# First attention rewritten feature-major, with the first routing inside its steps

## The chip, the core and the metric

The kernel runs on one core of a Trainium2 chip. The core has five engines with an instruction stream each: TensorE (PE in the profile, with its weight loads as PEld) multiplies matrices from SBUF into PSUM, VectorE (DVE) and GpSimd (POOL) work elementwise, ScalarE (ACT) evaluates functions and copies out of PSUM, and SyncE (SP) issues transfers between HBM and SBUF. An engine takes its own instructions in the order written and waits at semaphores for the others. The metric is the device time of one execution in microseconds (us); the median of several runs stands for a kernel.

## The reference

Two layers, x of 16 sequences with 512 tokens of 256 features, float32. Shortened:

```python
x = x + attn_a(layernorm(x), ...)      # first layer
x = x + ffn(layernorm(x), Wg, w1, w2)
x = x + attn_b(layernorm(x), ...)      # second layer
x = x + ffn(layernorm(x), Wg, w1, w2)

def attn_a(x, wq, bq, wk, bk, wv, bv, wo, bo):   # 16 heads of 16 features
    scores = einsum('bhid,bhjd->bhij', q, k) / sqrt(16)
    mask = (abs(i - j) <= 2) | (i == 0) | (j == 0)
    scores = where(mask, scores, -1e9) + pos_bias(i - j)
    scores = where(scores < 0, -1e9, scores)
    return einsum('bhij,bhjd->bhid', softmax(scores), v) @ wo.T + bo

def ffn(x, Wg, w1, w2):                # 16 experts, 512 places each
    gate = softmax(x @ Wg); idx = argmax(gate)
    loc = (cumsum(onehot(idx)) - 1) at idx
    out = relu(x[places of e] @ w1[e]) @ w2[e]   # tokens with loc >= 512 give 0
    return out[idx, loc] * gate[idx]
```

A token of attn_a so attends to at most five neighbours and to token 0; token 0 attends to all. Where all scores of a token are below zero, the softmax is uniform and the answer is the mean of v.

## The kernel before

There are four stages, one after the other, with a barrier of all engines between them. `stage_a` is the first attention with its layer norm; it writes x1 to HBM. `stage_moe` named "m" routes the 8192 tokens (64 tiles of 128) to experts, scatters them as rows to HBM and runs the experts into x2. `stage_b` is the second attention, and `stage_moe` named "n" the second feed-forward. Buffers carry the stage's letter in the profile (a_, m_, b_, n_).

`stage_a` holds tokens on the partitions. It works through 8 chunks of 8 tiles, `chunk(c)` on each engine. PE transposes a tile and multiplies it with the three projections (L514); ACT copies the results out of PSUM. DVE multiplies q with k of each of the five neighbour offsets over 128x2048 elements (L408), sums each head's 16 products (L409), makes softmax weights (L420 to L432), and multiplies v by them offset by offset (L438) and adds these up (L440). POOL takes the products with token 0 and the mean and one offset (L243 to L262) and adds the residual (L232). PE then transposes and adds the two partial sums (L542) and multiplies with wo (L551). Row 0 of each sequence comes after the last chunk in a tail of its own (L464 to L493).

The first part of `stage_moe` is the routing: per chunk of 8 tiles, SP reads x1 (`chunk_in`) and writes it to x2 (`chunk_out`), DVE does the layer norm's statistics (L874), `choose` (L888 to L895) and `settle_places` (L900 to L916), PE the logits (L1020) and the counts (L1030), ACT the exponentials, POOL the scatter to `rows` (L779). `weights_in` of the first two experts is issued during the routing; `tokens_in` waits for the scatter (L734). The experts then follow, PE alternating between L1070 and L1079.

All orders are written by hand: each engine's program is a list of calls, and the semaphores between them are explicit. No scheduler is involved.

## Time and profile before

| | us |
|---|---|
| median of 3 runs (lowest to highest) | 3196.31 (3192.68 to 3197.04) |
| profiled execution | 3198.28 |
| its span in the profile | 3196.4 |
| stage a, to the first transfer of the next stage | 827.5 |
| routing of "m" | 134.4 |
| experts of "m" | 477.2 |
| second attention | 1154.4 |
| stage "n" | 602.9 |

The stages are stretches of the span; each ends where the next one's first transfer is issued. The span is 1.9 us shorter than the profiled execution's own time. Busy time counts an engine's instructions, not its waits; PE's granted clock is given as a share of full speed, so that 0.50 is 1.2 GHz and 1.00 is 2.4 GHz.

### The profile page before, as it was taken

What the parts mean: (1) busy time and instruction counts of PE and PEld (TensorE: products, weight loads), DVE (VectorE), ACT (ScalarE), POOL (GpSimd) and SP (SyncE); (2) the same over time, 40 slices, a digit from 0 to 9 for tenths busy, and PEclk for the clock granted to TensorE, in tenths of its full rate; (3) what the DMA queues carried; (4) which work ended last, traced back from release to release, by engine and by line L of the source; (5) the groups of instructions that cost most, each with busy time, mean ns of one, the idle gap of its engine ahead of it and who ended that gap; (6) DMA issues with size and microseconds to landing.
All of it is one profiled execution on the core that took longest, in us unless ns stands there. A gap on an engine that the chain in (4) does not pass through costs nothing. (4 is left out here: it accounts for less than half of the span.)

```text
span 3196.4 us, 38289 instructions
## 1 busy us (share of the span) xinstructions
PE 2526.8 (79%) x14108; PEld 1708.2 (53%) x14125; DVE 1744.6 (55%) x3288; ACT 882.3 (28%) x1566; POOL 972.5 (30%) x542
## 2 busy tenths in 40 slices
PE   1856665543558999985699999999998866999998
PEld 1544443332555666662356666666665555566666
DVE  6499999997452222217356665665665435222221
ACT  0232222220351011101034444444443445101110
POOL 0156666664161111110323234233232016111111
PEclk6987788876759999997689999999999965999999
DMA  3000000000662233314755665566566054223331
GB/s 143 1 0 27 27 26 33 33 28 25 242 232 96 92 108 115 118 53 135 121 90 109 99 102 101 110 102 103 107 100 101 28 200 175 94 94 105 110 115 47
DMA packets 221389, 299.48 MB, mean 94 GB/s; under 512 B 20573, under 2 KB 195709, under 8 KB 218186
## 3 DMA queue, kind: packets, MB, share of 16 engines
q1 hardware_dynamic: 202122, 253.54, 32.2%
q0 software_dynamic: 12448, 32.64, 2.8%
q10 hardware_dynamic: 6688, 11.54, 1.0%
q8 instruction: 84, 1.38, 0.2%
q14 instruction: 47, 0.39, 0.0%
HBM read 197.09 MB, written 101.07 MB: 93 GB/s over the span
## 5 line engine op out<-in xcount | busy, mean ns | idle before, releaser
L1561 DVE TENSOR_REDUCE b_mneg<-b_p_s 128x1 f32<-128x512 f32 (+3 forms) x1024 | 416.8, 484 | 36.1 <-PE b_p_s L1735 36.1
L1433 ACT ACTIVATE b_pt<-b_p_t 128x512 f32<-128x512 f32 (+1 forms) x512 | 340.2, 703 | 290.4 <-PE b_p_t L1747 290.2
L1734 PE MATMUL b_p_s<-b_ks,b_qs 96*128 96x512 bf16 (+3 forms) x1024 | 242.5, 312 | 21.5 <-DMA b_ks<-parts 19.9
L1746 PE MATMUL b_p_t<-b_qs,b_ks 99*128 99x512 bf16 (+3 forms) x1024 | 233.3, 302 | 21.7 <-DVE b_xr L1523 13.9
L542 PE MATMUL a_p_c<-a_ident,a_grp 128*128 128x128 f32 x512 | 81.1, 314 | 214.2 <-DVE a_grp L440 214.2
L1079 PE MATMUL n_p_y<-n_w,n_hT 128*128 128x256 f32 x1024 | 225.0, 380 | 1.6 <-issue 1.0
L1079 PE MATMUL m_p_y<-m_w,m_hT 128*128 128x256 f32 x1024 | 225.0, 380 | 1.5 <-issue 0.8
L1070 PE MATMUL n_p_h<-n_xeT,n_w 128*128 128x512 f32 x512 | 224.3, 596 | 0.9 <-DVE n_xeT L964 0.9
L1070 PE MATMUL m_p_h<-m_xeT,m_w 128*128 128x512 f32 x512 | 224.0, 596 | 0.9 <-DVE m_xeT L964 0.9
L1079 PEld LDWEIGHTS n_p_y<-n_w,n_hT 128*128 128x128 f32 x1024 | 193.2, 190 | 30.9 <-issue 5.3
L1079 PEld LDWEIGHTS m_p_y<-m_w,m_hT 128*128 128x128 f32 x1024 | 193.2, 190 | 30.9 <-issue 5.3
L542 PEld LDWEIGHTS a_p_c<-a_ident,a_grp 128*128 128x128 f32 x512 | 74.9, 227 | 223.3 <-issue 137.8
L1735 PE MATMUL b_p_s<-b_mask_s,b_ident_b 128*128 128x128 bf16 x1024 | 193.1, 226 | 0.0
L789 POOL DMA_INDIRECT out_x<-n_ye,n_dest x64 | 63.0, 984 | 409.7 <-DVE n_ye L979 403.0
L1747 PE MATMUL b_p_t<-b_mask_t,b_ident_b 128*128 128x128 bf16 x1024 | 186.6, 220 | 0.0
L791 POOL DMA_INDIRECT x<-m_ye,m_dest x64 | 61.4, 959 | 410.8 <-DVE m_ye L979 406.7
L1339 POOL TENSOR_TENSOR b_qp<-b_qf,b_qp 128x2048 bf16<-128x2048 f32 x16 | 65.2, 4074 | 341.7 <-ACT b_qp L1410 341.7
L1758 PE MATMUL b_p_p<-b_pt,b_vg 128*32 128x512 f32 (+3 forms) x2048 | 157.1, 448 | 15.2 <-ACT b_pt L1433 15.2
L1346 POOL COPY b_vg<-b_va 128x272 f32<-128x272 f32 x64 | 28.0, 438 | 460.7 <-PE b_p_p L1758 460.7
L1070 PEld LDWEIGHTS n_p_h<-n_xeT,n_w 128*128 128x128 f32 x512 | 98.0, 192 | 117.9 <-issue 117.2
L1070 PEld LDWEIGHTS m_p_h<-m_xeT,m_w 128*128 128x128 f32 x512 | 97.8, 191 | 117.7 <-issue 117.0
L1746 PEld LDWEIGHTS b_p_t<-b_qs,b_ks 99*128 99x128 bf16 x1024 | 100.2, 98 | 101.6 <-ACT b_pt L1433 34.8
(414 smaller groups left out, 4884.4 us busy)
## 6 DMA issues: line engine op xcount, KB each, us to landing
m_w<-in_L_ffn_w SPq DMA_DIRECT2D x32, 1024.0 KB, 8.6
n_w<-in_L_ffn_w SPq DMA_DIRECT2D x32, 1024.0 KB, 8.4
parts<-b_qp SPq DMA_DIRECT2D x16, 1536.0 KB, 6.1
b_qs<-parts SPq DMA_DIRECT2D x192, 128.0 KB, 4.6
b_ks<-parts SPq DMA_DIRECT2D x192, 128.0 KB, 7.4
rows<-m_ye ACTq DMA_DIRECT2D x16, 520.0 KB, 16.1
m_xe<-rows SPq DMA_DIRECT2D x16, 520.0 KB, 3.5
n_xe<-rows SPq DMA_DIRECT2D x16, 520.0 KB, 3.5
```

What stands on the lines that cost most here:

```text
L542: last = mm(p_c[:, i % 2, k * P:(k + 1) * P], grp[g][:, i, k * P:(k + 1) * P], ident[:, :], start=g == 0, stop=g == 1)
L789: dma = pool.indirect_dma_start(out[:, :], at, ye[:, par, c, :], None, bounds_check=N_TOK - 1, oob_is_err=False)
L1070: last = mm(p_h[:, j % 2, :], w1_s[:, par, c, j * P:(j + 1) * P], xeT[:, c, :], start=c == 0, stop=c == DC - 1)
L1079: last = mm(p_y[:, c % 2, 0:D], hT[:, j, c * P:(c + 1) * P], w2_s[:, par, j, :], start=j == 0, stop=j == FC - 1)
L1339: ch.then(pool.tensor_tensor(flat(qp[:, 1, :, :]), flat(qf[:, :, :]), flat(qp[:, 0, :, :]), ALU.subtract))
L1433: nc.scalar.activation(pt[:, g, lo:hi], p_t[:, :, :].rearrange("p a n -> p (a n)")[:, lo:hi], ACT.Exp).then_inc(exp_ev, 1)
L1561: red = lambda i, src: V.tensor_reduce(to(i), src, AX.X, ALU.max, negate=True)
L1734: mm(p_s[:, m, lo:hi], query(i), keys(i), start=True, stop=False, skip_group_check=True)
L1735: last = mm(p_s[:, m, hi - P:hi], ident_b[:, :], mask_s[:, :], start=False, stop=True, skip_group_check=True)
L1746: mm(p_t[:, bank, lo:lo + SEQ - j * P], key(j), queries(j), start=True, stop=False, skip_group_check=True)
L1747: last = mm(p_t[:, bank, lo:lo + P], ident_b[:, :], mask_t[:, :], start=False, stop=True, skip_group_check=True)
L1758: last = mm(p_p[g * GW:(g + 1) * GW, 0, b * P:SEQ], vg[:, b, g, :], pt[:, g, SPAN[b]:SPAN[b] + SEQ - b * P], start=b == 0, stop=b == BT - ...
```

## The change

`stage_a` is rewritten with features on the partitions: two halves (c) of 128 features, all 512 tokens of a sequence along the free axis. It takes one sequence (a batch, b) per step, in `for s in range(NB + 5)` with NB = 16, so 21 steps; in step s the projections of batch s, the softmax and most of the context of s - 1, the output product of s - 2, and the layer norm, the logits, the choice and the scatter of s - 3 to s - 5 stand beside each other.

In a step, DVE multiplies the queries in PSUM with five shifted windows of the keys at once (`products`, twice 2560 elements); ACT makes the products with token 0. PE sums the features of a head with 32-column products (`scores`), to 128 rows of 16 heads and 8 pieces of 64 tokens. The softmax then has 64 tokens times 6 or 7 slots in a row. PE spreads the weights over the features again (`broad`, four phases of half and piece parity, each of four products with 32 rows), DVE multiplies them with v (`context`, 1280 elements and 256 for row 0), ACT scales them with v of token 0 and with the mean, and POOL adds the seven slots (`sums`, per half 1024, 1024, 512 and 512 elements). PE multiplies with wo (`answers_`) and DVE adds the residual into `pay`, from which SP writes straight to x2; x1 no longer exists. `stage_moe` "m" becomes `stage_experts`, which issues tokens and weights of the first two experts after the barrier. The tables `taken` and `spare` live outside both. `stage_b` and "n" are as before.

```diff
--- before.py
+++ after.py
...
-def stage_a(nc, x, wq, bq, wk, bk, wv, bv, wo, bo, band_bias, first_bias, out):
...
+def stage_a(nc, x, wq, bq, wk, bk, wv, bv, wo, bo, tab, wg, tok, rows, out, taken, spare):
...
+            def sums(b, c):
+                pool.wait_ge(pv_act, 4 * b + 2 * c + 2)
+                wait(pool, o_ps, 2 * b)
+                ch.then(pool.tensor_tensor(pv[:, c, 0:2, :], pv[:, c, 0:2, :], pv[:, c, 2:4, :], ALU.add))
+                ch.then(pool.tensor_tensor(pv[:, c, 0:2, :], pv[:, c, 0:2, :], pv[:, c, 4:6, :], ALU.add))
+                ch.then(pool.tensor_tensor(pv[:, c, 0, :], pv[:, c, 0, :], pv[:, c, 1, :], ALU.add))
+                pool.tensor_tensor(cT[:, c, :], pv[:, c, 0, :], pv[:, c, 6, :], ALU.add).then_inc(ctx_ok, 1)
...
+            for s in range(NB + 5):
+                if live(s - 2):
+                    sums(s - 2, 1)
+                if live(s - 5):
+                    scatter(s - 5)
+                if live(s - 1):
+                    sums(s - 1, 0)
...
+            def broad(b, f):
+                c, u = phases[f]
+                act.wait_ge(pv_dve, 4 * b + f + 1)
+                act.wait_ge(v_ok, 2 * b + 2)
+                for s, scale in ((S_FIRST, vT[:, b % 2, c, REACH:REACH + 1]), (S_MEAN, vsum[:, b % 2, c:c + 1])):
+                    last = A(by_piece(pv[:, c, s, :])[:, :, u, :], p_b[:, :, s * PT:(s + 1) * PT], ACT.Copy, scale=scale)
+                last.then_inc(pv_act, 1)
...
+            def products(b, c):
+                dve.wait_ge(first_ok, 2 * b + c + 1)
+                wait(dve, s_ps, b)
+                V.tensor_tensor(prod[:, c, 0:OFF, :], p_w[:, c, :].unsqueeze(1).to_broadcast([P, OFF, SEQ]),
+                                window(kT[:, c, :], 0, [[1, OFF], [1, SEQ]]), ALU.mult).then_inc(prod_ok, 1)
+            def context(b, f):
+                c, u = phases[f]
+                dve.wait_ge(pb_ps, 4 * b + f + 1)
+                dve.wait_ge(v_ok, 2 * b + 2)
+                wait(dve, ctx_ok, 2 * (b - 1) + c + 1)
+                v = vT[:, b % 2, c, :]
+                V.tensor_tensor(pv[:, c, 0:OFF, :].rearrange("p o (j u t) -> p j u o t", u=2, t=PT)[:, :, u],
+                                p_b[:, :, 0:OFF * PT].rearrange("p j (o t) -> p j o t", t=PT),
+                                window(v, u * PT, [[2 * PT, JG], [1, OFF], [1, PT]]), ALU.mult)
+                V.scalar_tensor_tensor(junk[:, :, :], p_b[:, :, S_ROW * PT:], 1.0, window(v, REACH + u * PT, [[2 * PT, JG], [1, PT]]),
+                                       ALU.mult, ALU.mult, accum_out=r0[:, b % 2, c, u:u + 1]).then_inc(pv_dve, 1)
+            def first_token(b):
+                dve.wait_ge(pv_dve, 4 * b + 4)
+                dve.wait_ge(ctx_ok, 2 * b + 2)
+                V.tensor_tensor(cT[:, :, 0:1], r0[:, b % 2, :, 0:1], r0[:, b % 2, :, 1:2], ALU.add).then_inc(c0_ok, 1)
...
+            def scores(b):
...
+            def weights(b):
+                dve.wait_ge(e_out, b + 1)
+                ch.then(V.scalar_tensor_tensor(flat(e6), flat(s7[:, 0:OFF + 1, :]), 0.0, flat(e6), ALU.is_ge, ALU.mult))
+                ch.then(V.tensor_reduce(one(den), over(e6[:, :, :]), AX.X, ALU.add))
+                ch.then(V.scalar_tensor_tensor(den, pT[:, S_MEAN, :], float(SEQ), den, ALU.mult, ALU.add))
+                ch.then(V.reciprocal(den, den))
+                ch.mark(V.tensor_tensor(pT[:, 0:OFF + 1, :], e6[:, :, :], each(den), ALU.mult))
...
+            def residual(b, i):
+                dve.wait_ge(o_ps, 2 * b + i + 1)
+                rows_ = pay[:, BT * b + 2 * i:BT * b + 2 * i + 2, 0:D]
+                V.tensor_tensor(rows_, p_o[:, :].rearrange("p (t n) -> p t n", t=2), rows_, ALU.add).then_inc(x1_ok, 1)
+                dve.wait_ge(x1_ok, 2 * b + i + 1)
+                for t in range(2 * i, 2 * i + 2):
+                    ch.mark(V.bn_stats(bn2[:, t, :], pay[:, BT * b + t, 0:D]))
...
+            for s in range(NB + 5):
+                if live(s - 2):
+                    context(s - 2, 3)
+                if live(s - 1):
+                    scores(s - 1)
+                if live(s - 5):
+                    settle_places(s - 5)
+                if live(s - 1):
+                    row_max(s - 1)
+                if live(s + 1):
+                    scales1(s + 1)
+                if live(s - 3):
+                    scales2(s - 3)
+                if live(s - 1):
+                    row_parts(s - 1)
+                    weights(s - 1)
+                    row_weights(s - 1)
+                if live(s - 4):
+                    choose(s - 4)
+                if live(s - 2):
+                    first_token(s - 2)
+                if live(s - 1):
+                    context(s - 1, 0)
+                if live(s):
+                    products(s, 0)
+                if live(s - 2):
+                    residual(s - 2, 0)
+                if live(s - 1):
+                    context(s - 1, 1)
+                if live(s):
+                    products(s, 1)
+                if live(s - 2):
+                    residual(s - 2, 1)
+                if live(s - 1):
+                    context(s - 1, 2)
+                if live(s + 2):
+                    statistics1(s + 2)
+                if live(s - 2):
+                    statistics2(s - 2)
...
+            def values(b, c):
+                pe.wait_ge(k_ok, 2 * b + DC - c)
+                project(2 * D, c).then_inc(v_ps, 1)
...
+            def scores(b, c):
+                if c == 0:
+                    pe.wait_ge(row_ok, b + 1)
+                    wait(pe, p_ok, b)
+                pe.wait_ge(prod_ok, 2 * b + c + 1)
+                for u in range(2):
+                    n = 2 * c + u
+                    for j in range(JG):
+                        tokens = slice((2 * j + u) * PT, (2 * j + u + 1) * PT)
+                        last = mm(p_s[32 * j:32 * j + 32, 0:(OFF + 2) * PT], sel_s[:, n * 32:(n + 1) * 32], prod[:, c, :, tokens],
+                                  start=n == 0, stop=n == 3, skip_group_check=True)
+                if c == DC - 1:
+                    last.then_inc(s_ps, 1)
...
+            def broad(b, f):
+                c, u = phases[f]
+                pe.wait_ge(p_ok, b + 1)
+                wait(pe, pv_act, 4 * b + f)
+                for j in range(JG):
+                    at = slice(32 * j, 32 * j + 32)
+                    last = mm(p_b[:, j, :], sel_p[at, f * P:(f + 1) * P], pT[at, :, :].rearrange("p o t -> p (o t)"), start=True, stop=True)
+                last.then_inc(pb_ps, 1)
...
+            def answers_(b, i):
+                if i == 0:
+                    pe.wait_ge(c0_ok, b + 1)
+                    wait(pe, hot_ok, b - 1)
+                wait(pe, x1_ok, 2 * b + i)
...
+def stage_experts(nc, name, w1, w2, rows, out, taken, spare, skip):
...
+            for par in range(2):
+                tokens_in(par, par)
+            for par in range(2):
+                weights_in(par, par)
...
-    x1, x3 = dram("x1", (N_TOK, D)), dram("x3", (N_TOK, D))
+    x3 = dram("x3", (N_TOK, D))
     x2 = dram("x2", (2 * N_TOK, D))
     rows = dram("rows", (2 * N_TOK, PAY))
     parts = dram("parts", (2, 3, 4, P, SEQ), BF16)
-    tok, band_bias, first_bias = tables
-    stage_a(nc, rows_of(x), *a, band_bias, first_bias, x1)
-    stage_moe(nc, "m", x1, *ffn, tok, rows, x2, zero_rows=True, skip=False)
+    tok, attn = tables
+    wg, w1, w2 = ffn
+    with nc.sbuf_tensor("taken", [P, EXPERTS, ET], F32) as taken, nc.sbuf_tensor("spare", [P, 2, EXPERTS, ET], F32) as spare:
+        stage_a(nc, rows_of(x), *a, attn, wg, tok, rows, x2, taken, spare)
+        stage_experts(nc, "m", w1, w2, rows, x2, taken, spare, skip=False)
```

Where this puts the instructions. DVE of before, in a chunk of `stage_a` (a_prd is the buffer of products, a_e the weights, a_grp the sum); 8 tiles are in each row:

```order
L420 TENSOR_TENSOR a_s<-a_s,a_band 128x768
...
L422 TENSOR_REDUCE a_sm<-a_s 128x128
...
L426 TENSOR_TENSOR a_e<-a_s,a_sm 128x768
L428 SCALAR_TENSOR_TENSOR a_e<-a_s,a_e 128x768
...
L429 TENSOR_REDUCE a_sm<-a_e 128x128
...
L432 TENSOR_TENSOR a_e<-a_e,a_sm 128x768
...
L438 TENSOR_TENSOR a_grp<-a_xv,a_e 128x2048
...
L438 TENSOR_TENSOR a_prd<-a_xv,a_e 128x2048
...
L440 TENSOR_TENSOR a_grp<-a_grp,a_prd 128x2048
...
L408 TENSOR_TENSOR a_prd<-a_qkb 128x2048
...
L409 TENSOR_REDUCE a_s<-a_prd 128x128
```

DVE of the change, one step from the end of `choose` on, and the start of the next (a_pv holds the slots of the context, a_p_b the spread weights, a_p_w the queries, a_pay the residual):

```order
L489 TENSOR_TENSOR a_cT<-a_r 128x2
L479 TENSOR_TENSOR a_pv<-a_p_b,a_vT 128x4x5x64
L482 SCALAR_TENSOR_TENSOR a_junk,a_r<-a_p_b,a_vT 128x256
L469 TENSOR_TENSOR a_prod<-a_p_w,a_kT 128x2560
L533 TENSOR_TENSOR a_pay<-a_p_o,a_pay 128x2x256
L536 BN_STATS a_bn<-a_pay 128x6 x2
...
L494 TENSOR_TENSOR a_s<-a_p_s,a_tabs 128x448
L495 TENSOR_REDUCE a_rw<-a_s 128x1
L496 TENSOR_REDUCE a_sm<-a_s 128x64
...
L500 TENSOR_TENSOR a_e<-a_s,a_sm 128x384
```

The sums of products over a head's features and over the offsets have left DVE; its products now read PSUM on one side, and scores of one batch stand behind the last context of the batch before.

DVE of before, in the routing of "m" (`stats`, then `choose`), where no attention work stands:

```order
L881 RECIPROCAL m_pay<-m_pay 128x8
L882 SCALAR_TENSOR_TENSOR m_shift<-m_pay 128x8
L888 TENSOR_REDUCE m_route<-m_p_h 128x8
L889 TENSOR_TENSOR m_ex<-m_p_h,m_route 128x128
L890 TENSOR_TENSOR m_pick<-m_p_h,m_route 128x128
L891 SCALAR_TENSOR_TENSOR m_pick<-m_pick,m_table 128x128
...
L895 CAST m_hot_b<-m_hot 128x128
L874 BN_STATS m_bn<-m_pay 128x6 x8
```

DVE of the change, `weights` and `row_weights` of batch s - 1, then `choose` of s - 4 (L551 to L558, on a_p_o) and the context of s - 1:

```order
L520 SCALAR_TENSOR_TENSOR a_e,a_rw<-a_s,a_e 128x64
L512 SCALAR_TENSOR_TENSOR a_e<-a_s,a_e 128x384
...
L516 TENSOR_TENSOR a_pT<-a_e,a_sm 128x384
...
L527 TENSOR_SCALAR a_pT<-a_e,a_rw 128x64
L551 TENSOR_REDUCE a_route<-a_p_o 128x4
L552 TENSOR_TENSOR a_ex<-a_p_o,a_route 128x64
...
L557 TENSOR_TENSOR a_hot<-a_table,a_route 128x64
L558 CAST a_hot_b<-a_hot 128x64
L489 TENSOR_TENSOR a_cT<-a_r 128x2
L479 TENSOR_TENSOR a_pv<-a_p_b,a_vT 128x4x5x64
```

The routing's rows stand between the attention's, in every step.

PE of before, in a chunk: projections of the coming tiles, then transposes and products of the ready ones:

```order
L524 MATMUL a_p_x<-a_ident,a_stg 128x128 x2
L514 MATMUL a_p_qk<-a_wT,a_xT 128x512 x2
L515 MATMUL a_p_qk<-a_bias,a_ones_bf 128x512
L514 MATMUL a_p_v<-a_wT,a_xT 128x256 x2
...
L542 MATMUL a_p_c<-a_ident,a_grp 128x128 x8
L551 MATMUL a_p_o<-a_wT,a_cT 128x256 x2
L552 MATMUL a_p_o<-a_bias,a_ones_bf 128x256
```

PE of the change, one step: keys and values (L666), row 0's maximum (L701), logits (L737), queries (L682), `broad` (L714), `answers_` (L726), `scores` (L694), transposes (L646), counts (L747):

```order
L666 MATMUL a_p_w<-a_xT,a_wT 128x512 x6
L701 MATMUL a_p_s<-a_rp,a_tabs 128x8
...
L737 MATMUL a_p_o<-a_wg,a_x2T 128x16 x8
...
L682 MATMUL a_p_w<-a_xT,a_wT 128x512 x2
L683 MATMUL a_p_w<-a_ones_bf,a_bias 128x512
L714 MATMUL a_p_b<-a_pT,a_tabs 128x512 x4
...
L726 MATMUL a_p_o<-a_wT,a_cT 128x256 x2
L727 MATMUL a_p_o<-a_bias,a_ones_bf 128x256
...
L694 MATMUL a_p_s<-a_prod,a_tabs 32x448 x8
...
L646 MATMUL a_p_w<-a_ident,a_xs 128x128 x8
...
L747 MATMUL a_p_o<-a_hot_b,a_before 128x64
```

The transposes of the answers (L542) are gone, and 32-row and 32-column products stand between the full ones.

## Rows read from the trace of the kernel before

**Rows 1.** windows: busy us (instructions) of each engine, granted clock, DMA share, GB/s.

```profile
0.00:827.50 827.50, 458.16 (x1938) 320.27 (x1955) 695.47 (x480) 179.51 (x442) 395.09 (x76) 0.78 0.09 33
...
827.50:961.90 134.40, 71.01 (x457) 66.39 (x457) 68.31 (x319) 70.59 (x110) 65.95 (x72) 0.58 0.78 284
...
961.90:1439.10 477.20, 461.27 (x1664) 306.70 (x1664) 110.76 (x240) 47.60 (x80) 61.37 (x64) 0.98 0.28 97
```

**Rows 2.** groups of 0 to 836 us: busy us, mean ns, idle before.

```profile
L438 DVE TENSOR_TENSOR a_prd<-a_xv,a_e 128x2048 f32<-128x2048 f32 x24 | 147.7, 6156 | 3.1 <-DVE a_grp L440 1.9 <-DVE a_grp L438 1.0
...
L542 PE MATMUL a_p_c<-a_ident,a_grp 128*128 128x128 f32 x512 | 81.1, 314 | 214.2 <-DVE a_grp L440 214.2
```

**Rows 3.** timeline near 776 us, POOL and DVE: start us, us, engine, line, operation.

```profile
775.88 4.49 POOL L232 TENSOR_TENSOR a_xr<-a_xr,a_ob 128x2048 f32<-128x2048 f32 x1 [22.58 <-ACT a_ob L345]
...
776.61 4.84 DVE L469 TENSOR_TENSOR a_prd<-a_s,a_r 128x1024 f32<-128x1024 f32 x1
```

**Rows 4.** timeline near 1930 us, POOL and DVE.

```profile
1929.93 4.07 POOL L1341 TENSOR_TENSOR b_qp<-b_qf,b_qp 128x2048 bf16<-128x2048 f32 x1
...
1930.40 0.42 DVE L1523 TENSOR_TENSOR b_xr<-b_p_p,b_xr 128x256 f32<-128x256 f32 x1 [10.65 <-PE b_p_p L1694]
```

**Rows 5.** groups of 1500 to 2590 us, by form, DVE.

```profile
L1504 DVE TENSOR_TENSOR b_cx<-b_ob,b_rd 128x1024 f32<-128x1024 f32 x16 | 19.6, 1225 | 0.6
...
L1503 DVE RECIPROCAL b_rd<-b_ob 128x64 f32<-128x64 f32 x16 | 8.9, 553 | 0.5
```

**Rows 6.** timeline of one routing chunk of 8 tiles, DVE.

```profile
867.69 0.28 DVE L900 TENSOR_REDUCE m_route<-m_ex 128x8 f32<-128x128 f32 x1
...
870.43 0.29 DVE L888 TENSOR_REDUCE m_route<-m_p_h 128x8 f32<-128x128 f32 x1
...
872.61 2.70 DVE L874 BATCH_NORM_STATS2 m_bn<-m_pay 128x6 f32<-128x256 f32 x8
...
876.10 0.17 DVE L615 SCALAR_TENSOR_TENSOR m_tmp<-m_tmp 128x8 f32<-128x8 f32 x1
```

**Rows 7.** the chain that ended last, expert stage of the second layer.

```profile
2757.57 13.73 PE n_p_h L1070 x32
...
2771.30 0.87 PE n_p_x L1060 x8
```

**Rows 8.** timeline of PE, second attention and first routing.

```profile
931.57 3.73 PE L1020 MATMUL m_p_h<-m_wg,m_xT 128*128 128x16 f32 x32
...
1888.64 2.36 PE L1758 MATMUL b_p_p<-b_pt,b_vg 128*32 128x512 f32 x32 [0.19 <-ACT b_pt L1433]
```

**Rows 9.** windows again, shorter stretches, columns as in rows 1.

```profile
680.00:720.00 40.00, 17.93 (x104) 15.56 (x104) 38.00 (x20) 6.81 (x17) 14.84 (x3) 0.71 0.10 34
...
897.77:901.18 3.41, 3.41 (x18) 3.41 (x18) 1.36 (x11) 2.54 (x4) 2.50 (x4) 0.50 1.06 369
...
1574.40:1604.30 29.90, 26.86 (x128) 12.31 (x128) 28.50 (x71) 0.00 (x0) 0.00 (x0) 0.50 1.03 163
```

**Rows 10.** groups of 1500 to 2590 us, by form, ACT.

```profile
L1406 ACT COPY b_xT<-b_p_t 128x1024 f32<-128x1024 f32 x16 | 16.2, 1014 | 16.9 <-PE b_p_t L1638 16.9
...
L1394 ACT ACT_TABLE_LOAD x1 | 1.3, 1283 | 0.0
```

**Rows 11.** timeline at the stage ends, all engines.

```profile
13.63 1.94 PE L504 MATMUL a_p_x<-a_ident,a_qkb 128*128 128x128 f32 x8 [13.63 <-DMA a_qkb<-in_L_attn_a_wo]
...
824.54 0.57 SPq L211 DMA_DIRECT2D x<-a_ob  x1
...
827.51 1.05 SPq L722 DMA_DIRECT2D m_pay<-x  x2
...
961.88 0.81 SPq L734 DMA_DIRECT2D m_xe<-rows  x2
...
969.45 2.90 PE L1070 MATMUL m_p_h<-m_xeT,m_w 128*128 128x512 f32 x3 [0.88 <-DVE m_xeT L964]
```

**Rows 12.** page of the profile: DMA issues, KB each, median us to landing.

```profile
m_w<-in_L_ffn_w SPq DMA_DIRECT2D x32, 1024.0 KB, 8.6
```

1098 lines of the change are left out of this document (643 added, 455 removed).

## The prediction

> **What bounds the kernel now.** I read the windows by stage first. Stage a lasts 827.5 us with DVE busy for 695.5 of them and PE for 458.2; in a steady stretch DVE is busy for 38.00 of 40 us [rows 1, 9]. So DVE bounds that stage. The groups by line name its work: one multiplication of 128x2048 is 6156 ns, there are 24 of them and as many additions; PE's transposes of the sums waited 214.2 us for DVE [rows 2]. The routing is different: in 134.4 us no engine is busy for more than 71.0, and PE's granted clock is 0.58 [rows 1]. There the chunk's chain of waits is the limit, and the change can take that time whole only where its work fits beside the attention's. The experts (PE busy 461.3 of 477.2), the second attention and stage "n" are not touched, so the question is only when the first expert's product starts; before, that is at 969.45 us [rows 11].
>
> **DVE's new step.** I price its operations by two rows: a two-input operation on 1024 elements takes 1225 ns, an operation on 128 elements 0.29 us [rows 5, 6], so 0.16 us and 1.04 ns for each element. A step of one sequence then holds: four contexts (1280 and 256 elements) 4 x 2.02 = 8.1; two products of 2560, 5.65; two residuals with 512 elements and two statistics instructions (2.70/8 = 0.34 us each [rows 6]), 2.85; scores, with two passes over about 400 elements, 2.6; weights, with three such passes and a reciprocal of 0.55 [rows 5], 2.6; row 0's small operations 1.5; statistics of the two layer norms 3.25 and their scales 0.8. The routing of eight tiles takes 2.74 us in `settle_places` and 2.18 in `choose` by the differences of the starts at 867.69, 870.43 and 872.61 [rows 6]; half-width rows bring that to 2.45 and 1.75 for four tiles. The sum is **31.6 us** for 512 tokens. Before, (827.5 + 134.4)/16 = 60.1 us went to as many.
>
> **What POOL adds to it.** When both read two operands from SBUF, DVE waits: a 1024-element addition that takes 1.23 us alone took 4.84 while POOL added, and ended at 781.45, 1.08 us after POOL's addition ended at 780.37 [rows 3]. An operation with one operand in PSUM was not delayed: 0.42 us beside POOL, as elsewhere [rows 4]. In the change contexts, products and residuals all read PSUM; scores, weights, `settle_places` and `choose` do not all, with some 16 two-input operations between SBUF tiles in a row. POOL's additions cost 4.49 us for 2048 elements, 2.2 ns each [rows 3], so each `sums` of 3072 is 6.7, some 7 us with its starts. One of the two begins as ACT finishes the last `broad`, and so beside just these operations; the other falls beside products and contexts. The lock costs nothing if POOL's additions fall into DVE's waits, and 7.5 us if DVE stands for one whole burst. I take 5, since the row shows DVE held nearly to the end of an addition, but single-input operations go through between: 36.6.
>
> **PE's new step.** A float32 product instruction shows as two records; 32 records of 512 columns take 13.73 us in the experts [rows 7], so 1.68 ns a column. Keys, values and queries, 2048 columns each, are 3.4, 3.4 and, with their bias rows, 3.9; answers 3.8; sixteen transposes, at 0.87 us for eight [rows 7], 1.7; logits, half of a 3.73 us row [rows 8], 1.9; counts and row 0, 0.9. `scores` are 16 products of 448 columns into four groups of 32 columns. The row of that form shows the groups side by side: 5120 columns in 2.36 us, where four groups at once need 1280 x 1.68 = 2.15 [rows 8]; so 3.3 here. `broad` uses four groups of 32 rows, which no row shows. If they run side by side, the 16 products are 3.4 to 3.9 us; one after the other, 16 x 512 x 1.68 = 13.7. The nearest row is the column groups', so I take 3.9. The sum is 26.2 us at full clock, 36 with the dear `broad`. Both are below DVE's 36.6, with little room in the second. Switching between full and grouped products is at most 0.21 us by the same row (2.36 less 2.15), six times in a step, 1.3 us that DVE's bound hides.
>
> The Trainium skill, page "TensorEngine Tiling (Array Packing)", section Key Properties, says that a change of tiling mode drains TensorE, which speaks against a step that switches so often. By that rule each of twelve switches could stand for a product in flight, 0.86 us, so 10 us of PE in a step; by the row it is 1.3. The row is of a form with column groups only. The same section says that tiles work independently, by which `broad` would be the cheap one; no run here shows it.
>
> ACT's step is some 18 us: eight context scalings of 256, eight copies or products of 512, two of 1024 at 1.01 us, eight normalisations of 256, and two table loads of 1.28 [rows 10]. POOL's is about 20 with four scatters. Neither bounds.
>
> **Waits that are new.** PE's logits of s - 4 wait for `settle_places` of s - 5, as they share a PSUM tile; behind them in PE's order stand row 0's sum, the queries and the first `broad`. DVE reaches the end of `settle_places` some 7 us into its step (context 2.0, scores 2.6, itself 2.45), more with POOL's additions, and PE has by then done keys and values. It idles 4 to 5 us there, and DVE's first context is late by what of this the weights and `choose` do not cover. I add 2 us, also for a granted clock below full: **38.5 us a step**. At nothing for this wait it would be 36.6, with the whole 5 uncovered 41.6.
>
> **The sum.** In before the first product comes at 13.63 us, after the weights' transfer [rows 11]; with the transposes of four matrices the first step begins near 20. It has the whole chain of one batch and no cover, 25 us by the prices above; steps 1 to 4 fill up with 27, 32, 34.5 and 36; steps 5 to 15 are 11 x 38.5 = 423.5; the last five empty with 27, 20, 8, 9 and 10. The stage ends near 672, and the barrier costs 3, as from 824.54 to 827.51 [rows 11]. Then tokens and weights come together: before, the weights were there already, and from the issue of the tokens to the first expert product it was 969.45 - 961.88 = 7.6 us. A 1024 KB weight needs 8.6 us to land [rows 12], and here stands behind tokens and beside three others, so about 11.5. The first product is at 686.5 instead of 969.45, 283 us earlier. Against the profiled execution's own 3198.28 this gives 2915.3; that execution is 2 us over the median of the runs shown, so 2913, and I say **2915 us**. Each us of a step moves this by about 15 (eleven full steps and the parts of the ramps).
>
> **Rivals.**
> - *No lock.* If POOL's additions fall where DVE reads PSUM or waits, a step is 32 to 35 us, and the time 2820 to 2865. For it: half of `sums` stands beside products. Against it: the other half starts just at the scores.
> - *PE bounds the step.* It does so if its granted clock stays low for much of it, or if `broad` or the switches are dear. A mean clock of 0.6 makes 26.2 into 43.7. For it: stage a shows 0.78 as a whole and 0.71 in a steady stretch with PE busy 17.9 of 40 us, the routing 0.58, and there and in the second attention PE worked at 0.50 while it was busy 3.41 of 3.41 and 26.86 of 29.9 us [rows 1, 9]. Against it: PE is now wanted for two thirds of the time, more than in the old stage; the experts have 0.98. A step of 42 to 50 us gives 2965 to 3090.
> - *PE bounds it so far that the kernel is slower.* Both together, a dear `broad` and 0.50 throughout, make 72 us a step, and 2915 + 15 x 33.5 = 3418. It decides from 38.5 + 283/15 = 57.4 us a step on, which is PE's 36 us at a clock below 0.63. At half clock with the cheap `broad` a step is 52.4, still below that point.
> - *Another chain in order*, through the two PSUM tiles that keys, values, queries and transposes share, or through row 0's sums: five batches in flight leave a step for each hand-over, so I find 21 us of it at most, but not every wait is in my walk. 50 to 57 us a step, 3090 to 3190.
>
> **How the numbers follow.** The forecast, 35 to 41.5 us a step, is 2865 to 2960: 0.50. No lock 0.12, PE bound 0.27, the other chain 0.05, slower 0.05; no change within 0.2% (6 us, about what a measurement can tell) 0.01. The range leaves out the two ends: 2830, within the rival without the lock, to 3040, two thirds into PE's; some 0.8 lies between. Faster by over 0.2% are all cases but the last two, 0.94; slower 0.05.
>
> **What would show it.** Right: DVE busy over 90% of a steady step of about 38 us; additions or scores of several us beside POOL's `sums`; PE waiting at L737 for DVE; first expert product near 687 us. If the four products of `broad` take some 3.4 us a phase and not 0.9, the row groups are serial. A granted clock below 0.7 in steps 5 to 15 with PE busy most of them means that PE bounds it. Wrong altogether if the step's end hangs on a semaphore that my walk does not name, or if the rates for four-dimensional views in `context` and `products` are not those of plain rows: twice the price there would be 13.7 us a step, 205 us in all.

## The result

The changed kernel takes **2905.9 us** (median; 2897.8 to 2909.5) against 3196.7 us before (3192.7 to 3199.1): a ratio of 0.909, 95% interval 0.907 to 0.911. The prediction was 2915, in a range of 2830 to 3040.

The windows by stage of the profiled execution after, which answer to [rows 1] (time, busy us with instructions of PE, PEld, DVE, ACT and POOL, granted clock, DMA share, GB/s):

```profile
0.00:665.69 665.69, 503.78 (x2433) 256.54 (x2433) 557.87 (x1373) 303.52 (x600) 305.11 (x209) 0.88 0.17 54
...
665.69:1147.41 481.72, 462.56 (x1664) 307.14 (x1664) 110.72 (x240) 47.57 (x80) 62.59 (x66) 0.98 0.30 105
...
1147.41:2293.30 1145.89, 989.09 (x7928) 629.64 (x7928) 690.92 (x1690) 465.88 (x744) 321.53 (x194) 0.95 0.55 99
```

The first attention, with the routing inside, ends at 665.69 us; before, both ended at 961.9. DVE is busy for 557.9 us of it instead of 695.5 and 68.3 in two stages. The experts lost 4.5 us (481.7 instead of 477.2), as their weights are now fetched behind the barrier:

```profile
665.69 0.82 SPq L867 DMA_DIRECT2D m_xe<-rows  x2
...
676.88 0.50 PEld L992 LDWEIGHTS m_p_h<-m_xeT,m_w 128*128 128x128 f32 x2 [4.80 <-DMA m_w<-in_L_ffn_w]
```

Tokens are asked for at 665.69, and the first expert product runs at 676.88, 11.2 us later, where [rows 11] show 7.6. It is 292.6 us earlier than before. The stages behind have no changed code; in this execution the second attention took 1145.9 us, 8.5 less than in the one shown of before, and the other three runs took 2904 to 2910 us.

A steady step, timeline of DVE (start us, us, engine, line, operation, idle before and what ended it). L489 stands once in each step, so the step is 370.44 - 332.81 = 37.63 us:

```profile
332.81 0.15 DVE L489 TENSOR_TENSOR a_cT<-a_r 128x2 f32<-128x2 f32 x1
...
335.40 1.49 DVE L479 TENSOR_TENSOR a_pv<-a_p_b,a_vT 128x1280 f32<-128x1280 f32 x1 [2.44 <-PE a_p_b L714]
...
356.37 1.77 DVE L497 TENSOR_SCALAR a_rp<-a_tabs,a_rw 128x8 f32<-128x8 f32 x1
...
358.37 2.58 DVE L500 TENSOR_TENSOR a_e<-a_s,a_sm 128x384 f32<-128x384 f32 x1
...
361.48 0.63 DVE L566 TENSOR_TENSOR a_seen<-a_seen 128x16 f32<-128x16 f32 x1
...
362.73 0.73 DVE L572 TENSOR_SCALAR a_route<-a_route 128x4 f32<-128x4 f32 x1
...
370.44 0.15 DVE L489 TENSOR_TENSOR a_cT<-a_r 128x2 f32<-128x2 f32 x1
...
373.02 1.49 DVE L479 TENSOR_TENSOR a_pv<-a_p_b,a_vT 128x1280 f32<-128x1280 f32 x1 [2.43 <-PE a_p_b L714]
```

POOL's `sums` of the second half of the features in the same step:

```profile
355.76 2.35 POOL L280 TENSOR_TENSOR a_pv<-a_pv 128x1024 f32<-128x1024 f32 x1 [3.85 <-ACT a_pv L362]
...
358.19 2.35 POOL L281 TENSOR_TENSOR a_pv<-a_pv 128x1024 f32<-128x1024 f32 x1
...
360.61 1.46 POOL L282 TENSOR_TENSOR a_pv<-a_pv 128x512 f32<-128x512 f32 x1
...
362.15 1.28 POOL L283 TENSOR_TENSOR a_cT<-a_pv 128x512 f32<-128x512 f32 x1
```

Of the four DVE rows between 356 and 364 us, three end within 0.04 us of the end of one of POOL's additions, and L500 0.41 us behind one. L497, L500, L566 and L572 take 1.77, 2.58, 0.63 and 0.73 us; in run 6 below, where POOL adds nothing at that time, they take 0.23, 0.56, 0.17 and 0.17. That is 4.6 us a step; L102 and L105 beside the other half's additions cost another 1.2. And DVE waits 2.44 us at the first context for PE's `broad` (L714). What PE did before it:

```profile
364.41 2.81 PE L737 MATMUL a_p_o<-a_wg,a_x2T 128*128 128x16 f32 x16 [4.01 <-DVE a_slot L578]
...
367.49 3.76 PE L682 MATMUL a_p_w<-a_xT,a_wT 128*128 128x512 f32 x4
...
371.60 1.34 PE L714 MATMUL a_p_b<-a_pT,a_tabs 32*128 32x512 f32 x8
...
372.87 1.98 PE L682 MATMUL a_p_w<-a_xT,a_wT 128*128 128x512 f32 x4
```

PE stood 4.01 us before the logits (L737) until DVE had settled the places of s - 5. Then four records of the queries took 3.76 us, and 1.98 in the other half of the same queries. The windows of the whole step, of that wait and of the stretch behind it tell why: the granted clock is 1.00 in the wait and 0.56 behind it, near the lower of its two levels (0.50, 1.2 GHz).

```profile
335.40:373.02 37.62, 31.09 (x152) 15.63 (x153) 34.02 (x85) 18.48 (x37) 18.61 (x12) 0.91 0.08 29
...
360.50:364.40 3.90, 0.00 (x0) 0.03 (x1) 3.59 (x16) 0.52 (x1) 2.78 (x3) 1.00 0.00 0
...
364.40:371.60 7.20, 7.19 (x23) 4.39 (x23) 5.68 (x26) 3.90 (x10) 3.90 (x4) 0.56 0.21 75
```

### The profile page after: what moved, and what is told of

Its sections match the earlier page's. It is cut to its first block and busy times, and to the rows that moved or that the text cites. A ratio compares the mean times of both kernels' runs of the same rounds, so it can differ in the third digit from the quotient of the medians.

```text
span 2896.1 us, 38206 instructions
## 1 busy us (share of the span) xinstructions
PE 2493.4 (86%) x14146; PEld 1572.7 (54%) x14146; DVE 1538.0 (53%) x3862; ACT 935.1 (32%) x1614; POOL 817.9 (28%) x605
## 5 line engine op out<-in xcount | busy, mean ns | idle before, releaser
L2109 PE MATMUL b_p_t<-b_qs,b_ks 99*128 99x512 bf16 (+3 forms) x1024 | 232.1, 301 | 21.6 <-DVE b_xr L1886 13.7
L280 POOL TENSOR_TENSOR a_pv<-a_pv 128x1024 f32<-128x1024 f32 x32 | 75.2, 2350 | 298.1 <-PE a_p_o L727 181.3
L915 ACT ACTIVATE m_hT<-m_p_h 128x512 f32<-128x512 f32 x64 | 38.2, 597 | 373.1 <-PE m_p_h L992 373.1
L1220 ACT ACTIVATE n_hT<-n_p_h 128x512 f32<-128x512 f32 x64 | 38.2, 597 | 368.8 <-PE n_p_h L1434 368.8
```

Source lines behind the costliest of these rows:

```text
L280: ch.then(pool.tensor_tensor(pv[:, c, 0:2, :], pv[:, c, 0:2, :], pv[:, c, 2:4, :], ALU.add))
L2109: mm(p_t[:, bank, lo:lo + SEQ - j * P], key(j), queries(j), start=True, stop=False, skip_group_check=True)
```

## The experiments

Each kernel was timed against the kernel before on the same chip; the chip is not the same for all of them, so the ratio (with its 95% interval) is what compares across runs. Times are medians. Experiments that leave something out say so in their expectation. Line numbers shift by a few where code was added.

**1 and 2. POOL's additions, by place.** Three of four additions of `sums` are left out, once for c = 1 (this diff), once for c = 0:

```diff
+                if c == 0:
-                ch.then(pool.tensor_tensor(pv[:, c, 0:2, :], pv[:, c, 0:2, :], pv[:, c, 2:4, :], ALU.add))
+                    ch.then(pool.tensor_tensor(pv[:, c, 0:2, :], pv[:, c, 0:2, :], pv[:, c, 2:4, :], ALU.add))
...
```

> Leaves out three of POOL's four additions for the second half of the features (c = 1), those that run beside DVE's scores and places; the sums of that half are so incomplete. In the changed kernel's steady step of 37.6 us, L497, L500, L566 and L572 took 1.77, 2.58, 0.63 and 0.73 us there, some 4.6 us above their own prices (0.17, 0.56, 0.17, 0.17). Theory (DVE is locked out by POOL's additions, and PE's logits then start late): about 4 us of these go, the places are settled earlier, and PE's wait at the logits goes too, with part of the 2.4 us for which DVE waits for the first spread weights. A step of 31 to 34 us, 2905 less 14 x 4 to 6 = 2820 to 2850 us. Rival 1 (these instructions wait for something else, such as ACT): no change, 2900 to 2910. Rival 2 (PE is the bound with some 31 us busy in a step, and DVE's delay only fills its waits): a step of 36 or more, 2880 or above.

> Leaves out the same three additions for the first half of the features (c = 0), which run beside products, contexts and statistics; the sums of that half are so incomplete. Just as much of POOL's work goes as in the run without the late additions. Theory (only operations with all operands in SBUF are held): only L102 and L105 there lose 0.2 and 1.0 us, so 1.2 us a step, 2905 less 14 x 1.2 = 2888, 2882 to 2900 us. Rival (POOL's time itself, or its chain to the products with wo, sets the step): the same gain as without the late additions, 2820 to 2850.

Measured: **2811.1 us** (ratio 0.880, 0.878 to 0.881) without the late additions, **2902.3** (0.908, 0.906 to 0.909) without the early ones. The first is a little below its theory's range. The same POOL work is worth 95 us at one place; at the other the 4 us are within the intervals, so no gain is shown, and the theory's 5 to 23 us did not come. DVE without the late ones (L498 is L497 of the change, L501 is L500, L480 the context):

```profile
342.96 0.69 DVE L498 TENSOR_SCALAR a_rp<-a_tabs,a_rw 128x8 f32<-128x8 f32 x1
...
343.88 0.56 DVE L501 TENSOR_TENSOR a_e<-a_s,a_sm 128x384 f32<-128x384 f32 x1
...
353.87 1.49 DVE L480 TENSOR_TENSOR a_pv<-a_p_b,a_vT 128x1280 f32<-128x1280 f32 x1 [0.83 <-PE a_p_b L715]
```

The two operations are down to 0.69 (one addition is left) and 0.56 us, and the wait for PE is 0.83 instead of 2.44. The step is 31 to 32 us: 4.1 us of lock are gone, and 1.6 of the wait with them. Without the early additions the statistics lost their 1.2 us as expected, but not the step, 37.57 us. PE and DVE there (L738 the logits, L683 the queries, L480 the context):

```profile
364.61 3.57 PE L738 MATMUL a_p_o<-a_wg,a_x2T 128*128 128x16 f32 x16 [4.01 <-DVE a_slot L579]
...
368.45 3.76 PE L683 MATMUL a_p_w<-a_xT,a_wT 128*128 128x512 f32 x4
...
336.65 1.49 DVE L480 TENSOR_TENSOR a_pv<-a_p_b,a_vT 128x1280 f32<-128x1280 f32 x1 [2.97 <-PE a_p_b L715]
```

And the window behind the wait:

```profile
364.70:372.80 8.10, 7.74 (x26) 5.29 (x31) 5.81 (x25) 3.95 (x11) 3.90 (x4) 0.50 0.19 67
```

The places were settled 27.8 us behind the first context instead of 28.9, but PE was as much earlier, waited 4.0 us as before, and then had a clock of 0.50 for 8.1 us: logits 3.57 us instead of 2.81, and DVE's wait 2.97 instead of 2.44. Of the 1.2 us that DVE gained, 0.5 went there; 0.23 it waited for row 0's sum, and the rest went in longer rows behind that sum and at L498.

**3 and 5. Filling PE's wait with the queries.** First PE's order alone; then ACT copies the values before the exponential of row 0 as well:

```diff
+                if live(s):
+                    queries(s, 0)
                 if live(s - 4):
                     logits(s - 4)
                 if live(s - 1):
                     row_sum(s - 1)
-                if live(s):
-                    queries(s, 0)
...
                     exponentials(s - 1)
+                if live(s):
+                    values(s)
+                if live(s - 1):
                     exponentials0(s - 1)
-                if live(s):
-                    values(s)
```

> PE's order alone: the first half of the queries stands before the logits and row 0's sum instead of behind them. Nothing is left out. In the changed kernel PE waits 4.0 us for the settled places, then runs at a granted clock of 0.56 for 7 us, and DVE waits 2.44 us for the first spread weights. Theory (the wait stands in the way of the queries, which need nothing from DVE's places): the queries fill PE's wait, the first spread weights come when DVE's weights are ready, and the 2.4 us go: a step near 35.2, 2905 less 13 x 2.4 = 2874, 2866 to 2885 us. Rival 1 (PE has no time to spare, its bound is some 31 us at a clock below full, and waits move elsewhere): less than 1 us a step, 2895 or above. Rival 2 (the queries come too early for ACT's values, which share their PSUM tile, and PE waits there instead): no change or slower, 2900 to 2920.

> As the run with the queries before the logits, and ACT copies the values of a batch before the exponential of row 0 instead of behind it; nothing is left out. In the run with PE's order alone, PE waited 5.42 us at the queries for ACT's values, which stood behind that exponential and so behind DVE's maximum of row 0. Theory (PE's wait for the places could be filled, only ACT's order was in the way): the values are copied near 3 us earlier than DVE's maximum, the queries run in PE's wait, the first spread weights are ready when DVE is, and the 2.44 us of DVE's wait go: a step near 35.2, 2905 less 14 x 2.4 = 2871, 2860 to 2885 us. Rival 1 (what delays the spread weights is PE's clock after its wait, and the wait only moves): a step of 36.5 or more, 2890 to 2910. Rival 2 (the values now delay the exponentials that DVE waits for): 2905 or above.

Measured: **2948.3 us** (0.923, 0.921 to 0.924) and **2911.2** (0.911, 0.909 to 0.913). The first is a miss, beyond even its second rival: PE waits for ACT's values, and row 0's sum, now behind the queries, holds up DVE (L682 the queries, L525 row 0's weights):

```profile
389.46 2.93 PE L682 MATMUL a_p_w<-a_xT,a_wT 128*128 128x512 f32 x3 [5.42 <-ACT a_vT L340]
...
355.40 0.15 DVE L525 SCALAR_TENSOR_TENSOR a_rw<-a_rw,a_p_s 128x1 f32<-128x1 f32 x1 [4.22 <-PE a_p_s L705]
```

In the second the queries do run in the old wait at full clock, and nothing is gained. PE and DVE (L715 `broad`, L683 the second half of the queries, L534 the residual):

```profile
382.29 2.09 PE L715 MATMUL a_p_b<-a_pT,a_tabs 32*128 32x512 f32 x8 [2.30 <-DVE a_pT L528]
...
384.31 3.78 PE L683 MATMUL a_p_w<-a_xT,a_wT 128*128 128x512 f32 x4
...
390.43 0.69 DVE L534 TENSOR_TENSOR a_pay<-a_p_o,a_pay 128x512 f32<-128x512 f32 x1 [1.42 <-PE a_p_o L728]
```

PE now has nothing to do a little later, for 2.30 us until DVE's weights are ready, and the clock falls there: the granted clock is 0.50 from 382.29 to 388.00 us. `broad` takes 2.09 us instead of 1.14, the queries 3.78, and DVE waits 0.42 us for `broad` and 1.42 for the answers; L102 is held 0.4 us longer beside POOL. That speaks for the first rival, though the median is 1 us above its range: a wait moved is a low clock moved. The second rival falls, as no row of DVE in that step waits for ACT.

**4. The dear end of `broad`.** All 128 rows in each of the sixteen products:

```diff
-                    last = mm(p_b[:, j, :], sel_p[at, f * P:(f + 1) * P], pT[at, :, :].rearrange("p o t -> p (o t)"), start=True, stop=True)
+                    last = mm(p_b[:, j, :], sel_p[:, f * P:(f + 1) * P], pT[:, :, :].rearrange("p o t -> p (o t)"), start=True, stop=True)
```

> Each of the sixteen products that spread the weights takes all 128 rows instead of its group of 32, so that the four of a phase can't run side by side; the numbers are so sums over all pieces. It has the price that the prediction kept as the dear end for these products, 0.86 us each and 3.43 us a phase instead of the 1.14 us measured. Theory (PE is not far below DVE, and the phases hang on each other by product, context, scaling, product): 9.2 us more of PE in a step, a step of 41 to 47 us, 2955 to 3035 us. Rival 1 (all hidden behind DVE): below 2920. Rival 2 (with PE busy all the time its clock is granted in full, and the full products spare the switches between forms): a step of about 40, 2935 to 2955.

Measured: **3028.0 us** (0.947, 0.945 to 0.949), as the theory had it. One phase, and a whole step:

```profile
349.62 3.60 PE L714 MATMUL a_p_b<-a_pT,a_tabs 128*128 128x512 f32 x8
...
348.90:393.40 44.50, 39.59 (x151) 21.03 (x151) 34.88 (x87) 18.48 (x37) 18.61 (x12) 0.92 0.07 24
```

A phase takes 3.60 us, and 1.14 in groups of 32 rows. PE is busy 39.6 of a step of 44.5 us, DVE 34.9: with full products in place of the groups PE comes first, at a time inside the prediction's rival (2965 to 3090).

**6, 9. The late additions moved.** POOL's `sums` of c = 1 wait for the next batch's first `broad`, and `cT` has two buffers; first_token, the answers and the residuals stand later in DVE's and PE's steps, and the scatter ahead of the additions in POOL's. In run 9 the additions also wait for the choice:

```diff
                 pool.wait_ge(pv_act, 4 * b + 2 * c + 2)
-                wait(pool, o_ps, 2 * b)
+                wait(pool, o_ps, 2 * (b - 1))
+                if c == 1 and live(b + 1):
+                    pool.wait_ge(pb_ps, 4 * b + 5)
+                if c == 1 and live(b - 2):        # run 9 alone
+                    pool.wait_ge(hot_ok, b - 1)
```

> POOL's additions of the second half of the features begin only when the next batch's first weights are spread, so that they run beside contexts and products; the products with wo, the residuals and row 0 of the context move later in the step, and the sums have a buffer for each of two batches. Nothing is left out. Theory (what the additions cost is their place, not their work): DVE's 4.6 us at L497, L500, L566 and L572 go as in the run without these additions, which had a step of 31.9; the late residuals may cost up to 1 us and the additions of the first half up to 1.2 at the statistics: a step of 31.5 to 34, 2810 to 2850 us. Rival 1 (POOL's work is needed where it stood, and the products with wo now come last): a step of 36 or more, 2880 or above. Rival 2 (operations with one operand in PSUM are held as well): DVE's contexts and products grow by as much as the scores lose, and the time stays near 2905.

> The run with the late additions, whose additions now also wait until DVE has chosen the experts of the batch before; nothing is left out. In that run the first addition began while DVE was still choosing, and DVE's cast of the choice took 2.27 us instead of 0.20, to the end of the addition, so that the first context began 2.2 us late; PE then waited 3.23 us for it, and the products behind ran at half speed (3.21 us for scores that took 1.71 in the other half). Theory (the lock again, moved to the cast): the cast takes 0.2 us, the first context comes some 2 us earlier, PE's wait shrinks to about 1 us: a step of 32 to 32.5 instead of 34.1, 2859 less 14 x 1.8 = 2833, 2820 to 2842 us. Rival (PE, busy some 30 us in a step, or ACT's scalings take over as the bound): 2848 or above.

Measured: **2858.6 us** (0.895, 0.893 to 0.897) and **2856.3** (0.895, 0.893 to 0.896). Both miss their theories: run 6 lies between its theory and its first rival, run 9 in its rival's range. Run 6 shows that the place is what cost, but gains only half of what leaving the additions out did. DVE, POOL and PE there (L499 and L502 are L497 and L500 of the change, now at their own price; L560 the cast of the choice, L716 `broad`, L696 `scores`):

```profile
329.84 0.23 DVE L499 TENSOR_SCALAR a_rp<-a_tabs,a_rw 128x8 f32<-128x8 f32 x1
...
330.30 0.56 DVE L502 TENSOR_TENSOR a_e<-a_s,a_sm 128x384 f32<-128x384 f32 x1
...
339.09 2.34 POOL L282 TENSOR_TENSOR a_pv<-a_pv 128x1024 f32<-128x1024 f32 x1 [0.85 <-PE a_p_b L716]
...
339.21 2.27 DVE L560 CAST a_hot_b<-a_hot 128x64 bf16<-128x64 f32 x1
...
344.24 2.09 PE L716 MATMUL a_p_b<-a_pT,a_tabs 32*128 32x512 f32 x8 [3.23 <-ACT a_pv L364]
...
346.26 3.21 PE L696 MATMUL a_p_s<-a_prod,a_tabs 128*32 128x448 f32 x16
```

POOL began 0.12 us before the last operation of `choose`, a cast, which took 2.27 us instead of 0.20; the context was late, PE waited 3.23 us for it and then ran at half speed (`scores` 3.21 and 1.71 us in its two halves). Run 9 takes the cast out of the way: it does shorten steps, to 32.2 us, but only some; others stay at 33.9. A short stretch of run 9 (window), and PE and DVE in a long step (L730 the answers, L537 the residual):

```profile
317.00:349.00 32.00, 27.28 (x150) 14.05 (x151) 29.23 (x86) 18.18 (x37) 18.16 (x13) 1.00 0.10 34
...
215.99 2.08 PE L730 MATMUL a_p_o<-a_wT,a_cT 128*128 128x256 f32 x4 [1.62 <-DVE a_cT L493]
...
219.92 0.69 DVE L537 TENSOR_TENSOR a_pay<-a_p_o,a_pay 128x512 f32<-128x512 f32 x1 [2.24 <-PE a_p_o L731]
```

At a clock of 1.00 PE is busy 27.3 of 32 us; in the long step the answers take 2.08 instead of 1.13 us, behind waits of 1.16, 0.72, 0.97 and 1.62, and DVE waits 2.24 us for them. PE waited as long in the short steps (1.62 us before the answers at 317.75 us); what differs is the granted clock, 0.50 from 216.1 to 219.3 us and 1.00 from 287.8 to 413.9, in the short steps. And the lock has moved once more, to first_token (L493), which has two operands in SBUF and took 0.15 us in the change. It takes 1.14 to 1.16 in the full steps of run 9, and 0.67 to 0.73 in most of run 6, to the end of an early addition (L284):

```profile
347.57 2.35 POOL L284 TENSOR_TENSOR a_pv<-a_pv 128x1024 f32<-128x1024 f32 x1
...
348.79 1.16 DVE L493 TENSOR_TENSOR a_cT<-a_r 128x2 f32<-128x2 f32 x1
```

PE's 1.62 us before the answers are a wait for it.

**7. Late additions and queries first together.**

> The late additions and the order of queries and values together; nothing is left out. Theory: without the lock the places are settled before PE has done its values, so that little of PE's wait is left to fill; 0.8 us of DVE's wait was left in the run without the late additions: at most that, 0 to 12 us below the run with the late additions alone, 2800 to 2845. Rival 1 (PE, with 31 us busy in a step, is now the bound): the same as that run within 5 us. Rival 2 (the two gains add up, 2.4 us and 4.6 to 5.8 us a step): 30 us or more below it, 2790 or less.

Measured: **2884.9 us** (0.903, 0.901 to 0.905), 26 above run 6, outside all three. The values, now ahead of row 0's exponential, delay it, and DVE (L523 row 0's weights) waits 1.15 us for it; in run 6 it did not:

```profile
355.18 0.23 DVE L523 SCALAR_TENSOR_TENSOR a_e<-a_s,a_e 128x64 f32<-128x64 f32 x1 [1.15 <-ACT a_e L373]
```

**8, 10, 12. Products without use in PE's waits.** Run 8 is the changed kernel with

```diff
+            def filler(b):
+                wait(pe, pv_act, 4 * b)
+                for i in range(5):
+                    mm(p_b[:, i % JG, :], wT[:, 0, 0:P], xT[:, 0, :], start=True, stop=True)
             def logits(b):
+                if live(b + 3) and live(b + 4):
+                    filler(b + 3)
```

and runs 10 and 12 are run 9 with such products: two behind the queries, into `p_s`; or one ahead of `scores`, into `p_s`, and two ahead of the answers, into `p_o`.

> Five products of 512 columns without use, into the tile of the spread weights, which nobody reads at that time, stand in PE's order ahead of the logits, where PE waited 4.0 us for the settled places; all else is the changed kernel's. In it PE's granted clock was 1.00 up to that wait and 0.56 in the 7.2 us behind it, with logits in 2.81 us, four records of the queries in 3.76 (1.98 in the other half) and the first spread weights in 1.41 (1.14 in the other phases). Theory (the wait lets the clock fall, and the clock is what makes DVE wait 2.44 us for the spread weights): the clock stays at 1.00, 2 to 3 us of PE's time are saved behind the wait, and DVE's wait falls to 0.4 or less: a step near 35.5, 2875 us, 2868 to 2888. Rival (the clock is not moved by that, or DVE waits for PE's order and not for its speed): the filler costs up to 0.4 us a step, 2900 to 2915.

> As the run with the gated late additions, with two products of 512 columns without use behind the second half of the queries, into the tile of the scores, which nobody reads then; nothing is left out. They stand where PE waits for ACT's scaling of the first context. Theory (PE's clock falls in that wait as it did ahead of the logits in the changed kernel): if the wait is still over 2 us, 1 to 1.5 us a step, 14 to 20 us below that run. Rival (the wait is only about 1 us now and the clock does not fall, or the filler itself makes the second spread weights late by its 1.7 us): 0 to 15 us above it.

> As the run with the gated late additions, with products of 512 columns without use at the two places where PE waits longest in its step: one ahead of the scores, into their own tile, where it waited 0.72 us, and two ahead of the products with wo, into their tile, where it waited 1.62; nothing is left out. In that run steps of 32.2 and of 33.9 us took turns; in one of the long ones PE had waited 4.5 of 8.5 us, and then took 2.08 and 1.70 us for products with wo that took 1.13 and 1.03 in the short ones, and DVE waited 2.24 us for them instead of 0.57. Theory (the long steps are those in which the clock fell in the waits): the clock stays at 1.00 and all steps are 32.2 to 32.6: some ten steps by 1.5 us, 2856 less 15 = 2841, 2834 to 2849 us. Rival (the fillers, 0.86 us each, delay the scores and the second batch's chain by what they exceed the waits, some 0.2 to 0.5 us a step, and the long steps have another cause): 2856 or above.

Measured: run 8 **2881.5 us** (0.902, 0.900 to 0.904), 24 us less for 4.45 us more of PE's work in each of twelve steps. PE there (L733 the filler, L744 the logits), and the window behind the old wait:

```profile
355.19 4.45 PE L733 MATMUL a_p_b<-a_xT,a_wT 128*128 128x512 f32 x10
...
359.48 1.85 PE L744 MATMUL a_p_o<-a_wg,a_x2T 128*128 128x16 f32 x16
...
361.41 1.96 PE L682 MATMUL a_p_w<-a_xT,a_wT 128*128 128x512 f32 x4
...
360.50:364.40 3.90, 3.67 (x23) 1.97 (x22) 3.62 (x12) 3.06 (x11) 2.92 (x3) 1.00 0.30 105
```

The clock stays at 1.00, the logits take 1.85 us and the queries 1.96 instead of 2.81 and 3.76, and the step is 35.1 us, as the theory had it: the 2.44 us of DVE's wait are gone, though the order of all that is used and every semaphore that PE waits for from DVE are the same. What is left is DVE's own work (29.4 us) and the lock (5.7). Run 10 is **2859.2** (0.895, 0.894 to 0.896), no better than run 9, as its rival had it: its 1.7 us of products are longer than the wait of 1.16 that they fill, and in some steps, up to 35.1 us long, the clock still fell to a mean of 0.90. Run 12 is **2844.4** (0.889, 0.887 to 0.891), inside its theory's range and the fastest with nothing left out. Its full steps are all 32.3 us; a window of 340 us of them:

```profile
160.00:500.00 340.00, 314.30 (x1639) 156.07 (x1648) 309.31 (x888) 192.09 (x392) 195.63 (x129) 1.00 0.10 34
```

The same window over nine steps of the changed kernel:

```profile
166.50:505.30 338.80, 280.00 (x1361) 139.65 (x1360) 306.32 (x768) 166.31 (x333) 167.61 (x108) 0.91 0.08 29
```

**11. The routing left out of the steps.** Logits, choice, places, counts and the second layer norm are gone, and tokens go to their own numbers.

> The changed kernel without the routing's work: no second layer norm, logits, choice, counts or places; tokens go to the places of their own numbers with a gate of 1, so the experts get other tokens, and as many. Scatter, zero rows and the experts are unchanged. In the changed kernel's step DVE spends 1.8 us in the choice, 3.4 in the places (0.95 of it held by POOL), 1.5 in the statistics, 0.8 in their small operations and 0.3 in scales for it, 7.8 in all, and PE 4.3. Theory (in a step bound by DVE the routing is paid in full, it is not hidden): 7.8 us a step and the 2.4 us of waiting for PE behind the places go, 27.5 to 30 us a step, and two or three of the last steps nearly vanish: 2905 less 15 x 7.6 to 10 and some 15, 2740 to 2780 us. Rival (the routing fills waits of DVE and costs little): 2860 or above.

Measured: **2827.9 us** (0.885, 0.884 to 0.887), between theory and rival. The routing costs 78 us inside the steps, and 134.4 by itself before [rows 1]. Of its 7.8 us of DVE in a step some 5 are paid, as most steps are 31.7 to 33.8 us long. DVE beside the late additions, where the places stood (L494 the scores' subtraction, L553 the copy of the numbers that stands in for the places):

```profile
328.04 2.59 DVE L494 TENSOR_TENSOR a_e<-a_s,a_sm 128x384 f32<-128x384 f32 x1
...
330.55 1.23 DVE L553 COPY a_pay<-a_table 128x4 f32<-128x4 f32 x1
```

The lock is not shorter but longer, 7.6 us in this step instead of 5.8: a copy of four elements now takes 1.23 us, to the end of an addition, and three small operations that the change did not hold, or held less, are held too. A part of the places' work had stood in time in which DVE would have been held anyway. DVE still waits 1.19 us for `broad`.

## Why the prediction was right

Its time was 9 us too long. DVE bounds the step, POOL holds it, and a wait of PE adds to that, as predicted; but a part of the closeness is luck. DVE's own work was put 2.2 us a step too high, the lock 0.8 and the wait 0.4 too low, which leaves about 1 us of 38.5. Term by term:

- *DVE bounds the step.* Predicted 31.6 us of its own work; measured 37.63 less 2.44 of wait and 5.8 of lock, 29.4. A context starts its successor after 1.75 us and not 2.02, a product after 2.73 and not 2.83, since consecutive operations overlap a little; by the prediction's own two prices a context is 1.92, and it does not say where 2.02 comes from. That is 1.3 of the 2.2; the rest is 0.2 to 0.3 each in the statistics, the scales and row 0's operations.
- *The lock.* Predicted 5 us a step in a range of 0 to 7.5; measured 4.6 at the late additions and 1.2 at the early. The rows and run 1 show the lock, and run 6 that the place decides: the same additions elsewhere cost 47 us less. The prediction took 5 since single-input operations would go through between the additions, and that does not hold: L497, L572, L105 and the cast of run 6 have one tensor input in SBUF, and were held too. Reductions (L496 in 0.81 us, as L513 with no addition beside it), statistics, reciprocals (L564, 0.18) and operations with a PSUM operand (L479, 1.47) were not. The Trainium skill, page "GPSIMD Engine Reference", section Key points, says that POOL's SBUF interfaces are shared with VectorE, with contention for instructions in a 2-port performance mode or with two SBUF inputs. The trace agrees for two SBUF inputs (L500, 2.58 us instead of 0.56); it does not show which of the single-input operations were in such a mode.
- *PE's wait at the logits.* Predicted 4 to 5 us, with 2 us passed on to DVE; measured 4.01 and 2.44. The prediction named first the part of the wait that DVE's work does not cover, and the clock beside it. It is the clock: filling the wait with useless products (run 8) took DVE's wait away, so nothing of it was left uncovered; filling it with useful ones (run 5) only moved the idle time and the slow products behind it. The size of this term was right by luck in so far as it was priced by the uncovered part.
- *PE's work.* Predicted 26.2 us at full clock; run 9 shows 27.3 in 32 us at 1.00. `broad` was the unknown price, 3.9 or 13.7 a step; it is 4 x 1.14 = 4.6. All of PE's excess over the sum is 1.1 us, 0.7 of it in `broad`, so the row's price for the switches stood. The Trainium skill, page "TensorEngine Tiling (Array Packing)", section Key Properties, says that a change of tiling mode drains TensorE. The 10 us that the prediction made of that for twelve switches did not come.
- *The ends.* The stage was to end near 675 with its barrier and ended at 665.69: eleven full steps by 0.9 us; the ramps together came out as summed. Behind it 11.5 us were forecast to the first product, and 11.2 passed.

Of the 291 us, run 11 attributes the shares: without any routing in it the new stage ends at 588.96, so the attention itself fell by 239 us, from 827.5, and the routing by some 56, from 134.4 to 78; the experts gave 4.5 back. In the windows DVE's busy time fell by 206 us, from 695.5 and 68.3 to 557.9, though some 5.8 us a step of the latter are lock. That the first share comes from DVE's sums over head features and offsets is argued from the rows; no run here undid that part alone.

## What to carry to other kernels

Price a step engine by engine from rows of the kernel before, then ask of each pair of VectorE and GpSimd work which of VectorE's operands lie in SBUF at that moment: the same additions cost 95 us beside softmax arithmetic and 47 less beside contexts and products, which read PSUM. A wait of TensorE can cost nothing itself and yet cost by the slower products behind it; before reordering useful work into it, find out with products without use what the clock alone is worth (24 us here), and keep them about as long as the wait: those of run 10, longer than theirs, gained nothing. When a lock or wait is removed, look at the next operation in line for it, as the cast of run 6 and first_token of run 9.

## What was not expected of the hardware

- Work that nobody reads made the kernel faster: five products of 512 columns, 4.45 us of PE, in each of twelve steps took the median from 2905.9 to 2881.5 us, and with three in run 12 all full steps took 32.3 us, where run 9 had 32.2 and 33.9; the granted clock was 1.00 instead of 0.96 over 340 us.
- Four products with 32 rows each, at different row groups, took 1.14 us, and the same with 128 rows 3.60.
- Some of VectorE's single-input operations between SBUF tiles (a cast of 64 elements, 2.27 us instead of 0.20; a copy of 4, 1.23 instead of 0.16) are held by GpSimd's additions like those with two inputs; a reciprocal (0.18 us) and reductions were not.
